# Additive attention of a four-layer tower: four of 32 argument steps of each query tile on GpSimd in place of ScalarE's bias

## Chip, cores and metric

One Trainium2 chip, of which the kernel uses one core; fp32 throughout. The metric is the device time of one execution in microseconds (us).

## The reference

A tower of four layers over 8 sequences of 512 tokens of width 128. The change touches the attention of the third layer, which is additive: for each query i and each key j of a sequence a sum of two 64-wide vectors goes through a tanh.

```python
def _L2_attn_ref(x, Wx, Wt, bt, Wa, ba):
    EPS = 1e-07
    k = x @ Wx
    q = x @ Wt
    h = jnp.tanh(q[:, :, None, :] + k[:, None, :, :] + bt)
    e = jnp.exp(jnp.einsum('bijq,qo->bij', h, Wa) + ba[0])
    s = jnp.sum(e, axis=-1, keepdims=True)
    a = e / (s + EPS)
    v = jnp.einsum('bij,bjd->bid', a, x)
    return v
...
    h = h + _L2_attn_ref(_layernorm(h, axis=-1), ...)
    h = h + _L2_ffn_ref(_layernorm(h, axis=-1), ...)
```

`_L2_ffn_ref` is a mixture of 8 experts of width 256, two per token, and is computed tile by tile behind the attention. The sequences give 8 x 512 x 512 x 64 = 134 million tanh.

## The kernel before

The program has three stages that run one after the other: the first layer, the second layer, and `attention_and_experts_to_mixture` (L2375), which does the third layer and leads into the fourth. Within the last one, the time from about 675 to 1730 us of the span is the attention of the third layer with its experts interleaved. This is the place of the change, and it is called the attention stage here.

**Tiles and steps.** Sequences are handled in four pairs. A pair's two sequences lie one above the other, 64 partitions each, so that one instruction of 128 partitions treats both. `KU` holds the keys' part (512 columns for a pair), `QU` the queries' part with the bias `bt` already added. A query tile `n` is 128 query positions of a pair; there are `COUNT` = 16 tiles. A tile has `CS` = 32 steps, and each step treats `CG` = 4 queries: four arguments of 128x512, one for each query, which is the keys' part plus one column of `QU` (`query(n, step, cc)`). A step's four arguments fill one buffer of 128x2048, `ARG(n, step)`; six such buffers, `NBUF`, go round (four of them in the tiles `KM`, two in `aa_args_and_rf_wgu`).

**Who does what in a step.** VectorE's `arguments` (L2536) writes the four arguments with four tensor-scalar instructions and counts up `arg`. ScalarE's `tanh` waits for `arg` and does the whole buffer in place with one activation of 2048 columns (L2720), then counts up `th`. TensorE's `iteration` waits for `th`, multiplies the buffer with `Wa` in four matmuls of 512 columns (L2871) and counts up `used`, by which the buffer is free. Before a buffer is filled, its writer waits for `used` of the step six back.

**The biased steps.** In four steps of each tile, `BIASED` = (8, 15, 17, 24), VectorE does nothing. ScalarE reads the keys' part itself and adds the query as the activation's bias, with four activations of 512 columns (L2717):

```python
if step in BIASED:
    if n * CS + step >= NBUF:
        act.wait_ge(used.sem, used.at(n, step - NBUF + 1))
    for cc in range(CG):
        last = nc.scalar.activation(ARG(n, step)[:, cc, :], KU[:, i * T:(i + 1) * T], ACT.Tanh, bias=query(n, step, cc))
```

**What runs between the steps.** The order is written out by hand: each engine's `iteration` goes through the 32 steps and, at numbered steps, does pieces of earlier tiles. ScalarE: the exponential of the scores, once per half tile (`score_exp`, L2682), and the experts' gate tanh (`units`, L2710, four a tile). VectorE: the experts' products with PSUM (L2608, L2614), their sum into `h` (L2623), the turned scores out of PSUM (L2541), the attended values (L2552) and the router with its norm (L188 is the norm's scaling, at step 16). TensorE: the transposes, the attended values and the experts. GpSimd: the norm's power -1/2 (`Norm.gpsimd`, L204), one instruction of 128x2 in each tile, which waits for VectorE's `var` (step 14) and for which VectorE's scaling at step 16 waits.

GpSimd's program in this stage before: a memset, the powers of the three norms of the later pairs, then 16 powers for the router (`norm2`), with the two of `norm_c` ahead of the last, and then the next stage's.

In the stages before, GpSimd has other work that the prediction reads: additions and products of SBUF tiles (L331 in the first layer; L1060, L1062 and L1065 in the second) beside VectorE's L464, L470, L1156 and L1214.

## Time and profile before

| | us |
|---|---|
| median of 3 timed runs (2180.07 to 2182.81) | 2180.18 |
| span of the profiled execution, first to last instruction | 2175.6 |
| TensorE busy in the span | 1813.3 (83%) |
| VectorE busy | 1740.1 (80%) |
| ScalarE busy | 1301.0 (60%) |
| GpSimd busy | 302.5 (14%) |

The profile is of one execution, for which the page gives the span and no other time; the median of the timed runs lies 4.6 us over this span. The shares are means over stages with different limits. In the page's forty slices of 54 us ScalarE is at nine tenths or more from the fourteenth to the thirty-first and at one to three in the twelve first, so the shares of the whole say nothing of the attention stage: it has to be read by itself. The mean granted clock of TensorE is 0.921 of full speed over the span, and 1.00 in the middle of the attention stage.

### The profile page before, as it was taken

What the parts mean: (1) busy time and instruction counts of PE and PEld (TensorE: products, weight loads), DVE (VectorE), ACT (ScalarE), POOL (GpSimd) and SP (SyncE); (2) the same over time, 40 slices, a digit from 0 to 9 for tenths busy, and PEclk for the clock granted to TensorE, in tenths of its full rate; (3) what the DMA queues carried; (4) which work ended last, traced back from release to release, by engine and by line L of the source; (5) the groups of instructions that cost most, each with busy time, mean ns of one, the idle gap of its engine ahead of it and who ended that gap; (6) DMA issues with size and microseconds to landing.
All of it is one profiled execution on the core that took longest, in us unless ns stands there. A gap on an engine that the chain in (4) does not pass through costs nothing.

```text
span 2175.6 us, 31530 instructions
## 1 busy us (share of the span) xinstructions
PE 1813.3 (83%) x11836; PEld 945.3 (43%) x11836; DVE 1740.1 (80%) x4785; ACT 1301.0 (60%) x1355; POOL 302.5 (14%) x360
## 2 busy tenths in 40 slices
PE   6999998898766679999999999999999989765920
PEld 3566655676421124444344444344444464433610
DVE  3677558777777789999999999999999989893632
ACT  1222122232226999999999999999999821110410
POOL 6000012100334000000000000000000000056046
PEclk9899999897778999999999999999999999876965
DMA  5501000000001200000000000000000010012732
GB/s 158 204 1 40 1 18 13 2 1 1 0 1 38 74 1 1 1 1 1 1 1 1 1 1 1 1 1 1 1 1 1 1 78 1 0 72 73 231 91 76
DMA packets 45799, 64.97 MB, mean 30 GB/s; under 512 B 7744, under 2 KB 35920, under 8 KB 44880
## 3 DMA queue, kind: packets, MB, share of 16 engines
q1 hardware_dynamic: 39472, 48.25, 6.7%
q0 software_dynamic: 6176, 14.71, 2.4%
q8 instruction: 94, 1.54, 0.3%
q14 instruction: 57, 0.47, 0.1%
HBM read 37.77 MB, written 23.07 MB: 28 GB/s over the span
## 4 chain that ended last, share of the span: by engine, by line
ACT 46%; PE 8%; POOL 5%; issue 4%; DVE 4%; DMA 1%; POOLq 0%; DVEq 0%; SPq 0%
ACT KM L2720 23%; ACT aa_args_and_rf_wgu L2720 12%; ACT KM L2717 5%; POOL KM L2065 3%; POOL queues L2039 3%; ACT ST L2710 2%; ACT aa_args_and_rf_wgu L2717 2%; PE bank L2356 2%; PE bank_pair L1910 1%; ACT t512a L2682 1%; PE bank L2347 1%; PE bank_pair L2368 1%; DVE big L1800 1%; PE bank L2825 1%; PE bank_pair L1919 0%
## 5 line engine op out<-in xcount | busy, mean ns | idle before, releaser
L2720 ACT ACTIVATE KM<-KM 128x2048 f32<-128x2048 f32 x299 | 583.3, 2064 | 8.0 <-DVE KM L2536 8.0
L2536 DVE TENSOR_SCALAR KM<-big 128x512 f32<-128x512 f32 x1196 | 488.7, 478 | 16.8 <-PE bank L2871 10.7
L2871 PE MATMUL bank<-KM,w_a_wa 128*32 128x512 f32 x2736 | 366.7, 611 | 69.0 <-ACT KM L2720 50.8
L204 POOL TENSOR_TENSOR nrstd<-nrstd,minus_half 128x4 f32<-128x4 f32 (+1 forms) x80 | 78.5, 1006 | 1626.7 <-DVE nrstd L181 1626.6
L2720 ACT ACTIVATE aa_args_and_rf_wgu<-aa_args_and_rf_wgu 128x2048 f32<-128x2048 f32 x149 | 299.2, 2065 | 1.5 <-DVE aa_args_and_rf_wgu L2536 1.5
L2536 DVE TENSOR_SCALAR aa_args_and_rf_wgu<-big 128x512 f32<-128x512 f32 x596 | 244.3, 478 | 1.3 <-PE bank L2871 0.8
L2871 PE MATMUL bank<-aa_args_and_rf_wgu,w_a_wa 128*32 128x512 f32 x1360 | 182.4, 612 | 29.3 <-ACT aa_args_and_rf_wgu L2720 20.7
L2825 PEld LDWEIGHTS bank<-rf_wd,ST 128*128 128x128 f32 x992 | 120.4, 191 | 98.2 <-issue 85.6
L2871 PEld LDWEIGHTS bank<-KM,w_a_wa 128*32 128x32 f32 x2736 | 55.2, 108 | 206.3 <-ACT KM L2720 107.8
L2842 PE MATMUL bank_pair<-XT,aa_args_and_rf_wgu 128*128 128x256 f32 x512 | 142.9, 403 | 1.0 <-DVE ST L2608 1.0
L2825 PE MATMUL bank<-rf_wd,ST 128*128 128x128 f32 x992 | 142.8, 287 | 0.4 <-DVE h L2623 0.3
L2834 PE MATMUL bank_pair<-XT,aa_args_and_rf_wgu 128*128 128x256 f32 x512 | 141.9, 400 | 0.0
L2842 PEld LDWEIGHTS bank_pair<-XT,aa_args_and_rf_wgu 128*128 128x128 f32 x512 | 87.3, 189 | 106.4 <-issue 97.7
L2834 PEld LDWEIGHTS bank_pair<-XT,aa_args_and_rf_wgu 128*128 128x128 f32 x512 | 86.9, 189 | 92.2 <-issue 85.5
L2717 ACT ACTIVATE KM<-big 128x512 f32<-128x512 f32 x172 | 116.7, 875 | 0.0
L2608 DVE SCALAR_TENSOR_TENSOR ST<-ST,bank_pair 128x1024 f32<-128x1024 f32 x64 | 77.9, 1216 | 30.8 <-ACT ST L2710 30.8
L2710 ACT ACTIVATE ST<-bank_pair 128x1024 f32<-128x1024 f32 x64 | 74.9, 1171 | 19.4 <-PE bank_pair L2842 19.4
L609 ACT COPY KM<-bank_pair 128x512 f32<-128x512 f32 x32 | 17.2, 593 | 104.2 <-PE bank_pair L769 104.2
L2623 DVE SCALAR_TENSOR_TENSOR h<-bank,rf_w,h 128x128 f32<-128x128 f32 x256 | 77.2, 342 | 1.4 <-PE bank L2825 0.9
L2614 DVE TENSOR_TENSOR ST<-ST,bank_pair 128x1024 f32<-128x1024 f32 x62 | 75.2, 1212 | 0.7 <-PE bank_pair L2834 0.6
L2065 POOL DMA_INDIRECT KM<-results,cc_idx x64 | 60.6, 946 | 103.0 <-DMA results<-KM 83.8
L2162 DVE SCALAR_TENSOR_TENSOR h<-KM,share,h 128x128 f32<-128x128 f32 x64 | 18.2, 347 | 68.7 <-DMA KM<-results,cc_idx 68.7
(446 smaller groups left out, 2904.1 us busy)
## 6 DMA issues: line engine op xcount, KB each, us to landing
queues<-zeros SPq DMA_DIRECT2D x1, 8192.0 KB, 24.3
KM<-queues SPq DMA_DIRECT2D x32, 256.0 KB, 3.8
results<-KM SPq DMA_DIRECT2D x32, 256.0 KB, 3.9
aa_args_and_rf_wgu<-in_w SPq DMA_DIRECT2D x1, 4096.0 KB, 13.9
mf_tv<-in_task_W SPq DMA_DIRECT2D x1, 2048.0 KB, 10.2
la_v<-in_task_W SPq DMA_DIRECT2D x1, 2048.0 KB, 8.5
big<-XN SPq DMA_DIRECT2D x8, 256.0 KB, 2.6
aa_args_and_rf_wgu<-in_wgu SPq DMA_DIRECT2D x1, 2048.0 KB, 8.3
```

Source lines behind the costliest of these rows:

```text
L204: self.nc.gpsimd.tensor_tensor(self.m.nrstd[s][:, 0:self.tiles], self.m.nrstd[s][:, 0:self.tiles], self.m.minus_half[:, 0:self.tiles], ALU ...
L2065: pool.indirect_dma_start(out=BACK[b % 4][:, k, c, :], out_offset=None, in_=m.results, in_offset=bass.IndirectOffsetOnAxis(ap=idx[:, b // ...
L2536: last = nc.vector.tensor_scalar(ARG(n, step)[:, cc, :], KU[:, i * T:(i + 1) * T], q, None, ALU.add)
L2608: nc.vector.scalar_tensor_tensor(TH, TH, 1.0, GATE[:, :, :], ALU.add, ALU.mult).then_inc(a1_sb.sem, 1)
L2623: last = nc.vector.scalar_tensor_tensor(h, OUT(j, v, x)[:, s * D:(s + 1) * D], WT[:, s, e:e + 1], h, ALU.mult, ALU.add)
L2710: nc.scalar.activation(TH, GATE[:, :, :], ACT.Tanh, scale=0.5).then_inc(th_sb.sem, 1)
L2717: last = nc.scalar.activation(ARG(n, step)[:, cc, :], KU[:, i * T:(i + 1) * T], ACT.Tanh, bias=query(n, step, cc))
L2720: last = nc.scalar.activation(ARG(n, step), ARG(n, step), ACT.Tanh)
L2825: last = nc.tensor.matmul(OUT(j, v, x)[:, s * D:(s + 1) * D], AC(j, v)[:, x, o:o + P], wd[:, e, a, :], start=a == 0, stop=a == HB - 1)
L2834: last = nc.tensor.matmul(LIFT[:, x, a * TOK:(a + 1) * TOK], wgu[:, e, 1, a, :], XMT[parity][:, 0:TOK], start=True, stop=True)
L2842: last = nc.tensor.matmul(GATE[:, x, a * TOK:(a + 1) * TOK], wgu[:, e, 0, a, :], XMT[parity][:, 0:TOK], start=True, stop=True)
L2871: last = nc.tensor.matmul(m.bank[g][32 * cc:32 * cc + 32, :], w["a_wa"][:, 30 - 2 * k:62 - 2 * k], ARG(n, step)[:, cc, :], start=k == 0, s ...
```

## The change

GpSimd writes the arguments of four steps of each tile, `POOLED` = (8, 12, 18, 24). It does so with a tensor-scalar of two operations: the query's column is added, and the sum is multiplied by 1.0. No step is biased any more: ScalarE's `tanh` does every step with one activation of 2048 columns, and in the four steps it waits for GpSimd's signal `pooled` in place of `arg`. VectorE skips the four steps of `POOLED` in place of those of `BIASED`. On GpSimd the norm's powers stand between the arguments: a tile's arguments for steps 8 and 12, then the router's power of the tile before, then the arguments for steps 18 and 24.

```diff
@@ -2418,9 +2418,9 @@
     ones_in = sig("ones_in", 0)
     xt_ps, xt_sb, kq_ps, kq_sb, xa_kept = sig("xt_ps", 2), sig("xt_sb", 2), sig("kq_ps", 2), sig("kq_sb", 2), sig("xa_kept", 32)
 
-    BIASED = (8, 15, 17, 24)
-    args_before = lambda step: step - sum(b < step for b in BIASED)
-    arg, th, used = sig("arg", CS - len(BIASED)), sig("th", CS), sig("used", CS)
+    POOLED = (8, 12, 18, 24)
+    args_before = lambda step: step - sum(b < step for b in POOLED)
+    arg, pooled, th, used = sig("arg", CS - len(POOLED)), sig("pooled", len(POOLED)), sig("th", CS), sig("used", CS)
     ex, tr_ps, et, o_ps, den, ha_sb = sig("ex", 2), sig("tr_ps", 2), sig("et", 2), sig("o_ps", 1), sig("den", 2), sig("ha_sb", 2)
 
 
@@ -2515,19 +2515,37 @@
         @block.gpsimd
         def _(pool):
             nc.gpsimd.memset(XA[:, :, D:D + 1], 1.0).then_inc(ones_in.sem, 1)
-            for i in range(1, PAIRS):
-                norm.gpsimd(pool, i - 1)
+            def arguments(n, i, step):
+                if n * CS + step >= NBUF:
+                    pool.wait_ge(used.sem, used.at(n, step - NBUF + 1))
+                for cc in range(CG):
+                    last = nc.gpsimd.tensor_scalar(ARG(n, step)[:, cc, :], KU[:, i * T:(i + 1) * T], query(n, step, cc), 1.0, ALU.add, ALU.mult)
+                last.then_inc(pooled.sem, 1)
+
             for n in range(COUNT):
-                if n == COUNT - 1:
-                    norm_c.gpsimd(pool, 0)
-                norm2.gpsimd(pool, n)
+                if n and n % NC_ == 0:
+                    pool.wait_ge(kq_sb.sem, kq_sb.at(n // NC_ - 1, 2))
+                if n == 0:
+                    norm.gpsimd(pool, 0)
+                for step in POOLED[0:2]:
+                    arguments(n, n // NC_, step)
+                if n:
+                    norm2.gpsimd(pool, n - 1)
+                else:
+                    norm.gpsimd(pool, 1)
+                arguments(n, n // NC_, POOLED[2])
+                if n == 0:
+                    norm.gpsimd(pool, 2)
+                arguments(n, n // NC_, POOLED[3])
+            norm_c.gpsimd(pool, 0)
+            norm2.gpsimd(pool, LAST)
             batch_gpsimd(pool)
             mixture_gpsimd(pool)
 
         @block.vector
         def _(dve):
             def arguments(n, i, step):
-                if step in BIASED:
+                if step in POOLED:
                     return
                 if n * CS + step >= NBUF:
                     dve.wait_ge(used.sem, used.at(n, step - NBUF + 1))
@@ -2710,15 +2728,11 @@
                     nc.scalar.activation(TH, GATE[:, :, :], ACT.Tanh, scale=0.5).then_inc(th_sb.sem, 1)
 
             def tanh(n, i, step):
-                if step in BIASED:
-                    if n * CS + step >= NBUF:
-                        act.wait_ge(used.sem, used.at(n, step - NBUF + 1))
-                    for cc in range(CG):
-                        last = nc.scalar.activation(ARG(n, step)[:, cc, :], KU[:, i * T:(i + 1) * T], ACT.Tanh, bias=query(n, step, cc))
+                if step in POOLED:
+                    act.wait_ge(pooled.sem, pooled.at(n, POOLED.index(step) + 1))
                 else:
                     act.wait_ge(arg.sem, arg.at(n, args_before(step) + 1))
-                    last = nc.scalar.activation(ARG(n, step), ARG(n, step), ACT.Tanh)
-                last.then_inc(th.sem, 1)
+                nc.scalar.activation(ARG(n, step), ARG(n, step), ACT.Tanh).then_inc(th.sem, 1)
 
             def project(i, step):
                 if step == 6:
```

How the instructions stand now. First GpSimd, at the beginning of the attention stage and in its first full tile (`nrstd` is the norm's variance and then its root, `KM0`, `KM1` and `aa_args_and_rf_wgu` hold the buffers, `big` holds the keys' and queries' parts). Before:

```order
L2517 MEMSET big 128x32
L204 TENSOR_TENSOR nrstd0<-nrstd0,minus_half 128x4
L204 TENSOR_TENSOR nrstd1<-nrstd1,minus_half 128x4
L204 TENSOR_TENSOR nrstd0<-nrstd0,minus_half 128x4
L204 TENSOR_TENSOR nrstd1<-nrstd1,minus_half 128x4
L204 TENSOR_TENSOR nrstd0<-nrstd0,minus_half 128x4
L204 TENSOR_TENSOR nrstd1<-nrstd1,minus_half 128x4
L204 TENSOR_TENSOR nrstd0<-nrstd0,minus_half 128x2 x15
```

The 15 last are the router's powers of the first 15 tiles, one behind the other. The same engine in the changed kernel:

```order
L204 TENSOR_TENSOR nrstd0<-nrstd0,minus_half 128x4
L204 TENSOR_TENSOR nrstd1<-nrstd1,minus_half 128x4
L2522 ISA
L2522 TENSOR_SCALAR KM1<-big 128x512 x4
L2522 TENSOR_SCALAR KM0<-big 128x512 x4
L204 TENSOR_TENSOR nrstd0<-nrstd0,minus_half 128x4
L204 TENSOR_TENSOR nrstd1<-nrstd1,minus_half 128x4
L2522 TENSOR_SCALAR KM0<-big 128x512 x4
L204 TENSOR_TENSOR nrstd0<-nrstd0,minus_half 128x4
L204 TENSOR_TENSOR nrstd1<-nrstd1,minus_half 128x4
L2522 TENSOR_SCALAR KM0<-big 128x512 x4
```

Four instructions a step have come in between the powers, and one ISA row stands ahead of the first of them and of no other.

Then ScalarE, late in one tile, around the router's copy (`XT1`). Before:

```order
L2710 ACTIVATE ST0<-bank_pair0 128x1024
L2720 ACTIVATE aa_args_and_rf_wgu<-aa_args_and_rf_wgu 128x2048
L2720 ACTIVATE KM0<-KM0 128x2048
L2717 ACTIVATE KM0<-big 128x512 x4
L2687 COPY XT1<-bank2 128x256
L2720 ACTIVATE KM1<-KM1 128x2048
L2717 ACTIVATE KM1<-big 128x512 x4
```

And now:

```order
L2728 ACTIVATE ST0<-bank_pair0 128x1024
L2735 ACTIVATE aa_args_and_rf_wgu<-aa_args_and_rf_wgu 128x2048
L2735 ACTIVATE KM0<-KM0 128x2048 x2
L2705 COPY XT1<-bank2 128x256
L2735 ACTIVATE KM1<-KM1 128x2048 x2
```

Each group of four activations of 512 columns has become one of 2048 columns, at the same place.

## Rows read from the trace of the kernel before

**Rows 1.** Timeline of ScalarE (start us, length us): one exponential, and eight tiles later.

```profile
853.10 0.71 ACT L2682 ACTIVATE t512a<-bank,w_a_ba 128x512 f32<-128x512 f32 x1
...
1375.80 0.93 ACT L2682 ACTIVATE t512a<-bank,w_a_ba 128x512 f32<-128x512 f32 x1
```

**Rows 2.** Busy us of each engine in this stretch.

```profile
core 0: us, PE busy (x) PEld busy (x) DVE busy (x) ACT busy (x) POOL busy (x), PEclk, DMA share, GB/s
853.10:1375.80 522.70, 493.75 (x3313) 216.93 (x3312) 503.54 (x1319) 522.70 (x418) 6.97 (x8) 1.00 0.00 1
```

**Rows 3.** Groups of ScalarE there (busy us, mean ns | idle before).

```profile
L2720 ACT ACTIVATE KM<-KM 128x2048 f32<-128x2048 f32 x151 | 292.4, 2041 | 0.0
L2720 ACT ACTIVATE aa_args_and_rf_wgu<-aa_args_and_rf_wgu 128x2048 f32<-128x2048 f32 x74 | 147.3, 2039 | 0.0
L2717 ACT ACTIVATE KM<-big 128x512 f32<-128x512 f32 x80 | 53.9, 858 | 0.0
L2717 ACT ACTIVATE aa_args_and_rf_wgu<-big 128x512 f32<-128x512 f32 x48 | 32.4, 859 | 0.0
```

**Rows 4.** Timeline: a whole tanh, a biased step, the next; TensorE's matmuls behind the first.

```profile
1024.39 1.99 ACT L2720 ACTIVATE aa_args_and_rf_wgu<-aa_args_and_rf_wgu 128x2048 f32<-128x2048 f32 x1
1026.19 2.65 ACT L2717 ACTIVATE KM<-big 128x512 f32<-128x512 f32 x4
1028.64 2.00 ACT L2720 ACTIVATE KM<-KM 128x2048 f32<-128x2048 f32 x1
...
1026.42 1.92 PE L2871 MATMUL bank<-aa_args_and_rf_wgu,w_a_wa 128*32 128x512 f32 x16
```

**Rows 5.** Groups of VectorE in the stretch of rows 2.

```profile
L2536 DVE TENSOR_SCALAR KM<-big 128x512 f32<-128x512 f32 x600 | 244.9, 478 | 0.4
L2536 DVE TENSOR_SCALAR aa_args_and_rf_wgu<-big 128x512 f32<-128x512 f32 x296 | 121.3, 479 | 0.2
L2608 DVE SCALAR_TENSOR_TENSOR ST<-ST,bank_pair 128x1024 f32<-128x1024 f32 x32 | 38.9, 1217 | 15.8 <-ACT ST L2710 15.8
L2614 DVE TENSOR_TENSOR ST<-ST,bank_pair 128x1024 f32<-128x1024 f32 x32 | 38.8, 1211 | 0.0
L2623 DVE SCALAR_TENSOR_TENSOR h<-bank,rf_w,h 128x128 f32<-128x128 f32 x128 | 38.6, 342 | 0.0
L2541 DVE COPY t512c<-bank 128x512 f32<-128x512 f32 x16 | 10.9, 680 | 0.0
L188 DVE TENSOR_SCALAR XN<-h,nmv,nrstd 128x128 f32<-128x128 f32 x16 | 4.7, 338 | 0.0
```

**Rows 6.** GpSimd: memset (group), then tensor-tensors (ns min/median/max, first and last start).

```profile
L1044 POOL MEMSET big<- 128x512 f32 x4 | 1.9, 527 | 5.3 <-POOLq L53 5.3
...
L331 POOL TENSOR_TENSOR h<-h,mf_ln x8: 1299/1386/1403, 278.0 to 356.5; 128x512 f32<-128x512 f32 x8
L1060 POOL TENSOR_TENSOR KM<-KM x32: 719/727/732, 574.8 to 671.1; 128x256 f32<-128x256 f32 x32
L1062 POOL TENSOR_TENSOR KM<-KM x32: 457/458/462, 575.6 to 671.9; 128x128 f32<-128x128 f32 x32
```

**Rows 7.** Timeline: VectorE's tensor-scalars beside GpSimd's; then L464, ns min/median/max.

```profile
277.98 1.40 POOL L331 TENSOR_TENSOR h<-h,mf_ln 128x512 f32<-128x512 f32 x1
278.09 1.38 DVE L464 TENSOR_SCALAR XN<-h,mf_mean,mf_rstd 128x128 f32<-128x128 f32 x1
...
279.55 1.39 POOL L331 TENSOR_TENSOR h<-h,mf_ln 128x512 f32<-128x512 f32 x1 [0.16 <-DVE XN L464]
279.65 1.37 DVE L470 TENSOR_SCALAR mf_gb<-w_ones,mf_gate_first,w_gate_row 128x128 f32<-128x128 f32 x1
...
L464 DVE TENSOR_SCALAR XN<-h,mf_mean,mf_rstd x16: 332/335/1377, 276.3 to 332.4; 128x128 f32<-128x128 f32 x16
```

**Rows 8.** Timeline and source: a VectorE tensor-tensor with both inputs in SBUF.

```profile
579.94 0.73 POOL L1060 TENSOR_TENSOR KM<-KM 128x256 f32<-128x256 f32 x1
579.97 0.84 DVE L1156 TENSOR_TENSOR be_gates<-be_gates,be_colsum 128x128 f32<-128x128 f32 x1
...
L1156 DVE TENSOR_TENSOR be_gates<-be_gates,be_colsum x16: 274/292/844, 503.1 to 610.3; 128x128 f32<-128x128 f32 x16
```

**Rows 9.** Timeline: a VectorE instruction with an input in PSUM.

```profile
583.25 0.73 POOL L1060 TENSOR_TENSOR KM<-KM 128x256 f32<-128x256 f32 x1
583.46 0.25 DVE L1214 SCALAR_TENSOR_TENSOR h<-bank,be_weights,h 128x128 f32<-128x128 f32 x1
```

**Rows 10.** Timeline: the router's power, and an argument instruction that starts within it.

```profile
1035.87 0.87 POOL L204 TENSOR_TENSOR nrstd<-nrstd,minus_half 128x2 f32<-128x2 f32 x1 [64.50 <-DVE nrstd L181]
1036.22 0.48 DVE L2536 TENSOR_SCALAR KM<-big 128x512 f32<-128x512 f32 x1
```

## Prediction

> **What bounds the kernel now.** I first cut the attention stage into query tiles. ScalarE's exponential of the first half of a tile's scores comes once per tile; it starts at 853.10 us and again, eight tiles later, at 1375.80 us [rows 1], so a tile takes 522.70 / 8 = 65.34 us. The busy time of each engine in exactly this stretch is the view that matters [rows 2]: ScalarE 522.70 of 522.70 us, which is never idle; VectorE 503.54 us, or 62.94 a tile; TensorE 493.75 us, or 61.7 a tile; GpSimd 6.97 us, under 0.9 a tile. ScalarE sets the pace, and VectorE stands only 2.40 us a tile behind it. Whatever ScalarE is given back, at most 2.40 us a tile of it can reach the end while VectorE's work is as it is. The sixteen tiles are the only part of the program that the change touches.
>
> **What ScalarE is given back.** The groups of ScalarE's instructions [rows 3] show 225 tanh of 2048 columns and 128 of 512 columns (4 steps x 4 instructions x 8 tiles). How long they hold the engine is read from starts, since neighbours overlap. A whole tanh starts at 1024.39 and what follows at 1026.19: 1.80 us. The four biased ones start at 1026.19 and the next at 1028.64: 2.45 us [rows 4]. A step that turns from biased to whole saves 0.65 us, four a tile save 2.6 us, and ScalarE would need 65.34 - 2.6 = 62.7 us a tile. That is just under VectorE's 62.94, so VectorE becomes the bound even if nothing is added to it. The gain is then capped at 16 x 2.40 = 38 us.
>
> **What VectorE does.** The same 28 steps of arguments as before: four steps were skipped before and four are skipped now, only others (12 and 18 in place of 15 and 17). 0 us of instructions. Of its idle time, 15.8 of 19.2 us in eight tiles is spent at L2608 on ScalarE's tanh of the gate [rows 5]; once VectorE is the late one, this wait goes, and the idle time with it. So I take its 62.94 us as the floor.
>
> **What GpSimd gets, and its price.** 16 instructions of 128x512 a tile, 256 in all, between SBUF and SBUF. No such instruction with one tensor input is in the trace, so I bound one. Below: a memset of 128x512 takes 0.527 us [rows 6], and it reads nothing. Above: a tensor-tensor of 128x512 takes 1.386 us [rows 6], and it reads two tensors. The tensor-tensors of 256 and 128 columns, 0.727 and 0.458 us [rows 6], give 2.10 ns a column over 0.189 us; with one tensor to read I halve the slope: 0.189 + 512 x 1.05 ns = 0.73 us. I take 0.73, nearer the memset, because both stream one tensor in one direction.
>
> The Trainium skill (GPSIMD Engine Reference, 4.1 Engine selection) says that GpSimd's elementwise work with one input runs at roughly line rate; by that the instruction would be near the memset's row, and the sum would be the lower end below.
>
> **What these 16 cost VectorE.** This is the term that decides. At 277.98 us GpSimd starts a tensor-tensor of 1.40 us, and VectorE's tensor-scalar L464, which starts at 278.09, takes 1.38 us; the next pair is 1.39 and 1.37 us [rows 7]. The median of L464 is 0.335 us [rows 7]. It ends about 0.08 us behind GpSimd's end: it waited for the whole GpSimd instruction. A VectorE tensor-tensor with both inputs in SBUF did so too, 0.84 us in place of 0.29, beside a GpSimd instruction of 0.73 us [rows 8]. VectorE's work with an input in PSUM did not: L1214 took 0.25 us wholly within a GpSimd instruction of 0.73 us [rows 9]. The argument instructions L2536 are of the first sort: SBUF to SBUF, 478 ns for 512 columns where the copy L2541 of 512 columns out of PSUM needs 680 [rows 5].
>
> The Trainium skill (SBUF — State Buffer, two separate sides) puts it as an exclusive lock on a port pair that both engines share, held for the whole instruction by whoever is first: a VectorE instruction in a two-port mode, or a GpSimd one. The trace agrees with it at [rows 7, 8]. It speaks against this change; without it the sum would be the rival that is faster.
>
> Now the size. VectorE lost 1.38 - 0.335 = 1.04 us to a GpSimd instruction of 1.40, and 0.84 - 0.29 = 0.55 us to one of 0.73: the GpSimd instruction's length less 0.36 and less 0.18, because part of VectorE's own work fits beside it. I take less 0.2, so 0.53 us for one of 0.73 us. It is lost only where VectorE wants to do arguments or the norm's scaling: (244.9 + 121.3 + 4.7) / 503.54 = 74% of its busy time [rows 2, 5]. The other quarter is work with PSUM in pieces of 0.27 to 1.2 us; I let it hide 60% of what falls on it, which makes the factor 0.74 + 0.26 x 0.4 = 0.84. Per tile: 16 x 0.53 x 0.84 = 7.1 us. VectorE then needs 62.94 + 7.1 = 70.1 us, 4.7 us more than a tile takes today, and 16 tiles cost **+76 us**. ScalarE (62.7) and TensorE (61.7) fit under it.
>
> **The other edits.** (a) ScalarE's tanh of steps 8, 12, 18 and 24 now waits for GpSimd. GpSimd may start when the step six back has been used, and ScalarE needs the result five steps after that, some 5 x 65.34 / 32 = 10 us by the pace now, less about 2 us until TensorE has used the buffer (it works off two steps behind a tanh in 1.92 us, [rows 4]). Four instructions of 0.73 and their waits for VectorE take 4 us. Cost 0; without cover it would come in at over 2 us an instruction. (b) GpSimd's power for the router's norm (0.87 us, [rows 10]) now stands behind the arguments of step 12, and ahead of those of step 18. VectorE needs it at its step 16, well after step 12's arguments are made, and step 18's buffer isn't free earlier. Cost 0; if it is late, VectorE stands at L188, with the arguments of steps 17 on queued behind. (c) Ahead of the first of the new instructions stands one ISA row more on GpSimd. No trace shows its price; it is paid once, within the 8 steps before the first result is wanted. 0 us, and 10 at most. (d) No DMA is moved, and SP has nothing new.
>
> **Sum.** Span 2175.6 + 76 = 2252 us. The median of the timed runs, 2180.18, lies 4.6 us over the profiled span; with it the forecast is **2256 us**. Ends of the unknown price: at 0.527 us an instruction VectorE loses 0.33 x 0.84 x 16 = 4.4, a tile takes 67.4, +2.0 x 16 = +32, 2212 us. At 1.386 us it loses 1.19 x 0.84 x 16 = 16.0, a tile takes 78.9, +13.6 x 16 = +217, 2397 us.
>
> **Rivals.**
> 1. *Faster: VectorE does not pay for GpSimd.* The point is the loss per GpSimd instruction: below 2.40 / 16 = 0.15 us VectorE keeps under today's pace. For it: the power instruction of 0.87 us leaves the argument instruction that starts within it at 0.48 us, unstretched [rows 10], so a GpSimd instruction need not hold VectorE all its time; and GpSimd might slip its 16 x 0.73 = 12 us into the 16 us a tile in which VectorE works on PSUM. Against it: the power reads two columns, the new instructions 512, like those of [rows 7]; and in [rows 7] GpSimd's instruction ran ahead of a VectorE instruction that stood right behind it, and did not let VectorE first work off what it had. Then VectorE bounds at 62.94 and half a microsecond of idle time: -1.9 x 16 = -30, 2150 us. Chance 0.11.
> 2. *A GpSimd instruction costs like a tensor-tensor or more*, 1.1 us and up: 0.9 x 0.84 x 16 = 12 us and up a tile, 75.0 us, +155 and up to +217 us, 2335 to 2400 us. For it: on GpSimd all arithmetic in the trace is of this price per column, and the new instruction does two operations. Against: one tensor less to read. Chance 0.12.
> 3. *GpSimd is late and ScalarE waits.* VectorE's runs of arguments could hold GpSimd off until over 2 us go by per instruction; each of four steps would then stop ScalarE for what exceeds 8 us, say 2 us: 8 a tile on ScalarE's 62.7 is 70.7, +86 us, 2266 us, the same time with another waiter. Chance 0.04.
> 4. *The two cancel*: a loss of 0.12 to 0.18 us an instruction, 2180 us within 0.2%. Nothing in the rows gives so small a loss. Chance 0.04.
>
> My forecast has 0.69, with a range of its own from 2205 to 2320 us. The range that should hold 8 in 10 goes from 2190 (a small loss) to 2330 (an instruction of 1.1 us) and leaves out rival 1, rival 4 and most of rival 2's upper part. 0.2%, about 4.4 us, is what a measurement of this kernel can tell from no change. Faster by over that is rival 1, 0.11; within it rival 4, 0.04; slower all the rest, 0.85.
>
> **What would show it.** A tile of about 70 us between ScalarE's exponentials; VectorE busy close to all the time; the argument instructions no longer all near 478 ns [rows 5] but some stretched to about 0.9 us, always beside a GpSimd instruction; ScalarE idle for some 7 us a tile, ended by VectorE's arguments; 256 GpSimd instructions of about 0.73 us. The forecast is wrong if argument instructions beside GpSimd stay at 0.48 us, if ScalarE still has no idle time, or if its idle time is ended by GpSimd.

## The result and the profile after

The median of 20 timed runs is 2185.49 us (2180.93 to 2187.94), beside 2179.83 us for 20 runs of the kernel before on the same chip. The ratio is 1.0022, with a 95% interval of 1.0013 to 1.0031: slower by 5.7 us, where I had forecast 76. The span of the profiled execution grew from 2175.6 to 2183.1 us.

The page of the kernel after, span and part 1 (share of the span):

```profile
span 2183.1 us, 31599 instructions
...
PE 1812.2 (83%) x11836; PEld 945.0 (43%) x11836; DVE 1775.9 (81%) x4785; ACT 1264.3 (58%) x1163; POOL 584.1 (27%) x616
```

Busy us of each engine in eight tiles of the attention stage, cut by the same exponential (L2700 now) as [rows 1, 2]:

```profile
core 0: us, PE busy (x) PEld busy (x) DVE busy (x) ACT busy (x) POOL busy (x), PEclk, DMA share, GB/s
859.90:1384.10 524.20, 492.40 (x3313) 218.00 (x3313) 520.89 (x1322) 504.73 (x321) 144.09 (x136) 1.00 0.00 1
```

A tile takes 524.20 / 8 = 65.53 us, 0.19 more than before. The roles have changed: VectorE is busy 65.11 us a tile and has 0.4 left, ScalarE is busy 63.09 (forecast 62.7) and stands idle 2.4. Groups of VectorE, ScalarE and GpSimd in this stretch (busy us, mean ns | idle before, and what ended it), to be read beside [rows 3, 5]:

```profile
L2554 DVE TENSOR_SCALAR KM<-big 128x512 f32<-128x512 f32 x596 | 252.0, 496 | 0.4
L2554 DVE TENSOR_SCALAR aa_args_and_rf_wgu<-big 128x512 f32<-128x512 f32 x302 | 127.3, 494 | 0.2
L2626 DVE SCALAR_TENSOR_TENSOR ST<-ST,bank_pair 128x1024 f32<-128x1024 f32 x32 | 38.9, 1216 | 0.0
L188 DVE TENSOR_SCALAR XN<-h,nmv,nrstd 128x128 f32<-128x128 f32 x16 | 8.6, 579 | 0.0
L2607 DVE TENSOR_TENSOR rf_e<-rf_t_v 128x2 f32<-128x2 f32 x8 | 4.3, 536 | 0.3
...
L2708 ACT ACTIVATE rf_e<-rf_e 128x2 f32<-128x2 f32 x8 | 1.6, 204 | 14.7 <-DVE rf_e L2607 14.7
...
L2522 POOL TENSOR_SCALAR KM<-big 128x512 f32<-128x512 f32 x88 | 92.3, 1065 | 228.2 <-PE bank L2885 228.2
L2522 POOL TENSOR_SCALAR aa_args_and_rf_wgu<-big 128x512 f32<-128x512 f32 x40 | 42.7, 1083 | 127.2 <-PE bank L2885 127.2
```

The wait of L2608 [rows 5], now L2626, is gone. The argument instructions have grown by 15 to 18 ns on average, not by hundreds. And it is **GpSimd that is slow**: 1.07 us an instruction on average. By origin, its instructions are:

```profile
L2522 POOL TENSOR_SCALAR KM<-big x176: 683/692/11731, 686.8 to 1717.9; 128x512 f32<-128x512 f32 x176
L2522 POOL TENSOR_SCALAR aa_args_and_rf_wgu<-big x80: 683/689/3587, 765.1 to 1652.4; 128x512 f32<-128x512 f32 x80
...
who waited for it (us, times):
  ACT KM L2735: 6.9, 2
```

(min/median/max ns.) The price of one is 0.69 us, near the 0.73 of the prediction, and the median is nearly the least value: over half are not disturbed at all. Single ones take 3.6 or 11.7 us. The timeline shows what those are (start us, length us, adjacent equal instructions as one row). GpSimd's group for step 8 beside VectorE in one tile:

```profile
1091.67 3.26 DVE L2554 TENSOR_SCALAR KM<-big 128x512 f32<-128x512 f32 x8
1091.90 5.59 POOL L2522 TENSOR_SCALAR KM<-big 128x512 f32<-128x512 f32 x4 [28.69 <-PE bank L2885]
1094.83 0.61 DVE L2641 SCALAR_TENSOR_TENSOR h<-bank,rf_w,h 128x128 f32<-128x128 f32 x2
1095.35 1.22 DVE L2626 SCALAR_TENSOR_TENSOR ST<-ST,bank_pair 128x1024 f32<-128x1024 f32 x1
1096.48 0.61 DVE L2641 SCALAR_TENSOR_TENSOR h<-bank,rf_w,h 128x128 f32<-128x128 f32 x2
1097.00 0.69 DVE L2559 COPY t512c<-bank 128x512 f32<-128x512 f32 x1
```

VectorE's eight argument instructions take 3.26 us, 0.40 from one start to the next, as if nobody were beside them. GpSimd's first instruction starts among them and ends at 1095.48, 3.59 us later, when VectorE has gone over to PSUM; the three others, 0.69 us each, lie beside VectorE's work with PSUM. VectorE lost nothing to this group. The group for step 12 is the other kind:

```profile
1101.10 2.47 DVE L2554 TENSOR_SCALAR aa_args_and_rf_wgu<-big 128x512 f32<-128x512 f32 x6
1101.54 4.92 POOL L2522 TENSOR_SCALAR KM<-big 128x512 f32<-128x512 f32 x4 [4.05 <-PE bank L2885]
1103.47 0.17 DVE L2564 TENSOR_SCALAR aa_sum<-bank 128x2 f32<-128x2 f32 x1
...
1104.52 2.60 DVE L2554 TENSOR_SCALAR KM<-big 128x512 f32<-128x512 f32 x4
```

Again the first one waits for the end of the run, but the last two meet VectorE's next four argument instructions, which take 2.60 us where 3 x 0.40 + 0.48 = 1.67 is their due: 0.93 lost to two. Step 18's group stretches the two L188 behind it, to 0.58 us each on average from 0.34. Step 24's group stands beside the end of a run and the router's small instructions:

```profile
1059.30 2.02 DVE L2554 TENSOR_SCALAR KM<-big 128x512 f32<-128x512 f32 x4
1059.78 3.42 POOL L2522 TENSOR_SCALAR aa_args_and_rf_wgu<-big 128x512 f32<-128x512 f32 x4 [9.61 <-PE bank L2885]
...
1062.01 0.54 DVE L2607 TENSOR_TENSOR rf_e<-rf_t_v 128x2 f32<-128x2 f32 x1
...
1062.86 0.37 DVE L1700 TENSOR_SCALAR rf_t_place<-rf_t_i 128x4 f32<-128x4 uint32 x1
```

The four arguments take 2.02 us in place of 1.67, L2607 takes 0.54 in place of 0.16, L1700 0.37 in place of 0.17. So a tile loses nothing at step 8, 0.9 us at step 12, 0.5 at step 18 and 0.9 at step 24, 2.3 us in all.

At the beginning of the stage the same thing is extreme. GpSimd's first group, for step 8 of the first tile:

```profile
686.80 13.87 POOL L2522 TENSOR_SCALAR KM<-big 128x512 f32<-128x512 f32 x4 [2.74 <-PE bank L2885]
...
687.61 3.25 DVE L2554 TENSOR_SCALAR aa_args_and_rf_wgu<-big 128x512 f32<-128x512 f32 x8
690.77 4.83 DVE L2554 TENSOR_SCALAR KM<-big 128x512 f32<-128x512 f32 x12
695.52 3.26 DVE L2554 TENSOR_SCALAR aa_args_and_rf_wgu<-big 128x512 f32<-128x512 f32 x8
698.69 1.45 DVE L167 BATCH_NORM_STATS2 nstat<-h 128x6 f32<-128x128 f32 x7
```

One GpSimd instruction of 11.73 us, the second of the group, stood behind 28 of VectorE's, and ScalarE waited for the group (its 6.9 us above). What ended the wait is not PSUM here: VectorE turned to L167, which reads `h` in SBUF, and its first seven took 1.45 us, each about the 0.28 us that L167 takes in every tile. So it is the end of the run of arguments that lets GpSimd in, and not every instruction of VectorE that reads SBUF collides with it. From VectorE's first argument instruction of the stage to the first exponential it is 50.6 us now and was 46.8.

So the 7.5 us between the spans are: 1.9 ahead of the stage, where nothing was changed; 3.8 in its beginning; some 0.19 x 15 = 2.9 in the tiles; and a rest of about -1. The last exponential comes 10.3 us later than before (1741.0 and 1730.7), so the tiles outside the eight cost some 2 us more than this and what lies behind the stage took 3 us less, though nothing was changed there.

### The profile page after: what moved, and what is told of

The parts are those of the page before. It is cut to its first block, busy times and chain, and to the rows that moved or that the text cites. A ratio compares the mean times of both kernels' runs of the same rounds, so it can differ in the third digit from the quotient of the medians.

```text
span 2183.1 us, 31599 instructions
## 1 busy us (share of the span) xinstructions
PE 1812.2 (83%) x11836; PEld 945.0 (43%) x11836; DVE 1775.9 (81%) x4785; ACT 1264.3 (58%) x1163; POOL 584.1 (27%) x616
## 2 busy tenths in 40 slices
DMA packets 45800, 64.97 MB, mean 30 GB/s; under 512 B 7744, under 2 KB 35920, under 8 KB 44880
## 4 chain that ended last, share of the span: by engine, by line
PE 27%; ACT 18%; DVE 14%; POOL 7%; issue 3%; DMA 0%; POOLq 0%; DVEq 0%
ACT KM L2735 11%; PE bank L2885 9%; ACT aa_args_and_rf_wgu L2735 5%; DVE KM L2554 4%; PE bank L2839 3%; PE bank_pair L2856 3%; POOL KM L2065 3%; POOL queues L2039 3%; PE bank_pair L2848 2%; DVE aa_args_and_rf_wgu L2554 2%; PE bank L2356 2%; PE bank L2794 1%; PE bank_pair L1910 1%; ACT ST L2728 1%; POOL KM L2522 1%
## 5 line engine op out<-in xcount | busy, mean ns | idle before, releaser
L2735 ACT ACTIVATE KM<-KM 128x2048 f32<-128x2048 f32 x342 | 632.2, 1905 | 14.9 <-DVE KM L2554 8.0
L2554 DVE TENSOR_SCALAR KM<-big 128x512 f32<-128x512 f32 x1192 | 504.3, 497 | 11.7 <-PE bank L2885 6.2
L2735 ACT ACTIVATE aa_args_and_rf_wgu<-aa_args_and_rf_wgu 128x2048 f32<-128x2048 f32 x170 | 318.3, 1905 | 2.0 <-DVE aa_args_and_rf_wgu L2554 2.0
L2522 POOL TENSOR_SCALAR KM<-big 128x512 f32<-128x512 f32 x176 | 197.0, 1135 | 454.6 <-PE bank L2885 454.6
L2554 DVE TENSOR_SCALAR aa_args_and_rf_wgu<-big 128x512 f32<-128x512 f32 x600 | 254.1, 495 | 3.5 <-PE bank L2885 3.1
L2522 POOL TENSOR_SCALAR aa_args_and_rf_wgu<-big 128x512 f32<-128x512 f32 x80 | 81.1, 1029 | 227.5 <-PE bank L2885 227.5
L2626 DVE SCALAR_TENSOR_TENSOR ST<-ST,bank_pair 128x1024 f32<-128x1024 f32 x64 | 77.9, 1217 | 5.0 <-ACT ST L2728 5.0
L2641 DVE SCALAR_TENSOR_TENSOR h<-bank,rf_w,h 128x128 f32<-128x128 f32 x256 | 77.5, 346 | 1.4 <-PE bank L2839 0.9
L2728 ACT ACTIVATE ST<-bank_pair 128x1024 f32<-128x1024 f32 x64 | 64.8, 1013 | 23.6 <-PE bank_pair L2856 23.5
```

The lines of the kernel that those rows point to most:

```text
L2522: last = nc.gpsimd.tensor_scalar(ARG(n, step)[:, cc, :], KU[:, i * T:(i + 1) * T], query(n, step, cc), 1.0, ALU.add, ALU.mult)
L2554: last = nc.vector.tensor_scalar(ARG(n, step)[:, cc, :], KU[:, i * T:(i + 1) * T], q, None, ALU.add)
L2626: nc.vector.scalar_tensor_tensor(TH, TH, 1.0, GATE[:, :, :], ALU.add, ALU.mult).then_inc(a1_sb.sem, 1)
L2641: last = nc.vector.scalar_tensor_tensor(h, OUT(j, v, x)[:, s * D:(s + 1) * D], WT[:, s, e:e + 1], h, ALU.mult, ALU.add)
L2728: nc.scalar.activation(TH, GATE[:, :, :], ACT.Tanh, scale=0.5).then_inc(th_sb.sem, 1)
L2735: nc.scalar.activation(ARG(n, step), ARG(n, step), ACT.Tanh).then_inc(th.sem, 1)
```

## The experiments

**Theory A.** The mechanism of the prediction is right (VectorE and GpSimd exclude each other, VectorE becomes the bound), but a GpSimd instruction that comes in during VectorE's run of arguments is mostly kept out until VectorE turns to other work, mostly with PSUM, so most of its work costs VectorE nothing. **Rivals:** the order of the work between VectorE and ScalarE sets the tile, and GpSimd is beside the point (C); nobody is kept out, and the two always take turns (E). The letters are those of the expectations, and each run has its own. In e1_preload theory A also holds that the first tile's trouble comes from the ISA row, and its rival B that GpSimd only waits there for VectorE.

The yardstick for all runs is VectorE's busy time a tile against that of a run with no GpSimd arguments, e2_none. Each step that VectorE has fewer is taken as 4 x 0.40 = 1.6 us, by the timeline above.

### e1_preload, e2_none: the parts alone

e1_preload is the changed kernel with one tiny instruction of the new form, and a memset and a wait ahead of it, in GpSimd's first block:

```diff
+ nc.gpsimd.tensor_scalar(m.early_out[:, :], m.early_in[:, 0:4], m.early_in[:, 4:5], 1.0, ALU.add, ALU.mult)
```

> The changed kernel, and one tiny GpSimd tensor-scalar in the program's first block, so that the library row that stood ahead of the first argument instruction comes at the program's start. Theory A: of the 7.5 us by which the span grew, the steady tiles make 15 x 0.19 = 3 us and the rest is paid once in the first tile, where the first argument instruction took 11.7 us and ScalarE waited 6.9 us for GpSimd. Then this kernel has a span of some 2177 to 2179 us, a first exponential at 721 to 722 us as before the change (727.0 with it), no argument instruction over 5 us, and the tiles stay at 65.5 us. Rival B: the 11.7 us are a wait for VectorE's runs or for a semaphore and not the load; then they stay where they are, and the span too (2183).

2185.84 us, ratio 1.0027 (1.0018 to 1.0036); a tile 65.56 us. The ISA row is gone from the stage, but the first exponential stays at 727.0, as in the changed kernel, and GpSimd's first long instruction is 11.73 us again. Theory A missed here (it wanted 721 to 722, and no argument instruction over 5 us) and rival B held: the row has no part in it, and GpSimd waits for VectorE's run.

e2_none leaves the arguments of the four steps out altogether, GpSimd's waits for `used` with them. ScalarE waits for `used` in place of `pooled` and takes the tanh of what the buffer holds, so the four steps' scores are not the reference's. GpSimd's part of the edit:

```diff
-                for cc in range(CG):
-                    last = nc.gpsimd.tensor_scalar(ARG(n, step)[:, cc, :], ...)
-                last.then_inc(pooled.sem, 1)
+                return
```

> The changed kernel without GpSimd's argument instructions: in steps 8, 12, 18 and 24 nothing writes the arguments, ScalarE takes the tanh of what the buffer holds (so these steps' scores are left out of the computation). Theory A: VectorE bounds the tile and loses 2.2 to 2.4 us of it to GpSimd; without GpSimd it needs 62.9 us plus at most 0.5 idle, a tile is 63.2 to 63.5 us, ScalarE is idle for 0.5 us of it, and the span is 2183.1 - 5 (load) - 15 x 2.2 = 2143 to 2150 us. Rival C: the order of the work between VectorE and ScalarE (ScalarE waits 14.7 of its 19.5 idle us at the router's exponential for VectorE) sets the tile, and GpSimd is beside the point: the tile stays at 65 us or over and the span at 2173 or over.

2146.72 us, ratio 0.9838 (0.9815 to 0.986). Busy times in eight tiles, columns as above:

```profile
853.47:1359.46 505.99, 492.32 (x3316) 217.12 (x3312) 502.67 (x1321) 503.78 (x321) 8.97 (x8) 1.00 0.00 1
```

VectorE 62.83, ScalarE 62.97, a tile 63.25. Theory A had 63.2 to 63.5, and rival C, which had 65 or over, is out. It is also the 2150 us of the prediction's rival 1, so the other terms hold within 0.3 us: ScalarE gets 65.34 - 62.97 = 2.4 us back, and VectorE's floor is 62.83. ScalarE is still the busier of the two by 0.1 us. The GpSimd instructions as they stand cost 65.53 - 63.25 = 2.28 us a tile, and VectorE's share of that is (520.89 - 502.67) / 8 = 2.28 us: **0.14 us for each of 16**, in place of 0.45. It is also the sum of the places above, 2.3 us.

### e6_scratch, e7_twice, e11_one_operation: more GpSimd

e6_scratch is the kernel before, with its biased steps, and 16 GpSimd instructions a tile whose results go to spare tiles and are used by no one:

```diff
+                    last = nc.gpsimd.tensor_scalar(ASIDE[cc], KU[:, i * T:(i + 1) * T], query(n, step, cc), 1.0, ALU.add, ALU.mult)
```

> The kernel before, with its biased steps, and GpSimd's 16 argument instructions a tile beside it, which write to spare tiles that nobody reads. Theory A: VectorE's 62.9 us a tile become 65.1 to 65.3 with the loss to GpSimd, which just fits under ScalarE's 65.34: tile 65.3 to 65.6 us, the time within 0.2% of before. This would show that the change moved the bound from one engine to the other by an equal amount. Rival C (GpSimd costs nothing, the order is what sets the tile): VectorE's busy time stays at 62.9 us a tile.

2194.44 us, ratio 1.0066 (1.0041 to 1.0091), a tile 66.33. VectorE 65.63, against 62.94 in the kernel before, so it lost 0.17 each. Theory A missed on all three numbers. VectorE came out above ScalarE's 65.47, both engines have idle time (0.7 and 0.9 us; nearly all of ScalarE's is at the router's exponential, behind VectorE), and a tile is longer than either needs. That this is a hand-over like the one below is not tested in this kernel.

e7_twice does each GpSimd argument twice, once to a spare tile, 32 a tile:

```diff
+                for cc in range(CG):
+                    nc.gpsimd.tensor_scalar(ASIDE[cc], KU[:, i * T:(i + 1) * T], query(n, step, cc), 1.0, ALU.add, ALU.mult)
```

> The changed kernel with GpSimd doing each argument instruction twice, first into a spare tile and then into the buffer: 32 instructions a tile in place of 16. Theory A: VectorE loses 2.2 to 2.5 us per 16, so 4.5 to 5 us a tile for 32, or more if the waits leave less of GpSimd in VectorE's PSUM time: tile 67.7 to 70 us, span 2220 to 2255 us. By my prediction's price (0.45 us an instruction) it would be 62.9 + 14.2 = 77 us a tile. ScalarE may also wait for GpSimd, since eight instructions a step need 5.5 us and a wait of up to 3.5 us for a run, against some 8.

2271.86 us, ratio 1.0422 (1.0394 to 1.045), a tile 71.73:

```profile
868.10:1441.97 573.87, 511.62 (x3320) 224.87 (x3312) 570.48 (x1321) 508.36 (x321) 228.73 (x264) 0.95 0.00 1
```

VectorE 71.31 and lost 8.5 us, or 0.27 for each of 32. The second 16 cost 6.2 us, near three times the first: what finds room beside PSUM work is nearly free, what doesn't is paid. My upper end of 70 was too low. ScalarE did wait for GpSimd, 23.7 us in the whole stage, but VectorE sets the tile.

e11_one_operation has the changed kernel's arguments without the product with one:

```diff
- ..., query(n, step, cc), 1.0, ALU.add, ALU.mult)
+ ..., query(n, step, cc), None, ALU.add)
```

> The changed kernel with GpSimd's arguments in the form of one operation (add, no product with one). By bout 6 of e5_bouts an instruction takes 1.55 us in place of 0.69, so 16 are 24.8 us a tile, over the 16 us in which VectorE works on PSUM. Theory A: the price counts, since what doesn't fit into that time is paid in turns: VectorE loses 9 to 14 us a tile or ScalarE waits for GpSimd, tile 71 to 78 us, total 2275 to 2390, ratio 1.04 to 1.10. Theory B: the one-operation form is slow only in the bout (its destination or its source), and the stage keeps 65.5 us a tile: ratio 1.00.

2246.16 us, ratio 1.031 (1.0286 to 1.0335), a tile 69.79: under theory A's 71 to 78, but in its direction, and far from theory B's 65.5. Busy times in eight tiles, then two groups of ScalarE there:

```profile
865.54:1423.86 558.32, 507.64 (x3308) 222.91 (x3312) 554.94 (x1322) 506.83 (x321) 257.19 (x136) 0.97 0.00 1
```

```profile
L2735 ACT ACTIVATE KM<-KM 128x2048 f32<-128x2048 f32 x171 | 316.9, 1903 | 14.4 <-POOL KM L2522 13.1 <-DVE KM L2554 0.8
L2735 ACT ACTIVATE aa_args_and_rf_wgu<-aa_args_and_rf_wgu 128x2048 f32<-128x2048 f32 x86 | 160.9, 1903 | 5.9 <-POOL aa_args_and_rf_wgu L2522 5.3 <-DVE aa_args_and_rf_wgu L2554 0.3
```

The same 16 instructions cost VectorE 6.5 us a tile, 0.41 each, and now ScalarE does wait for GpSimd, 18.4 us in eight tiles. The product with 1.0, which computes nothing, is worth 2246 - 2185 = 61 us.

### e5_bouts, e12_arrivals, e16_arrivals_spread: the two engines by themselves

e5_bouts puts bouts behind the changed kernel's work: VectorE does 12 or 24 instructions of one shape and GpSimd comes in with four to six. A bout is, cut:

```diff
+ for k in range(12):
+     last = nc.vector.tensor_scalar(V(k), src[:, :], q, None, ALU.add)
...
+ for k in range(4):
+     last = nc.gpsimd.tensor_scalar(G(k), src[:, :], q, 1.0, ALU.add, ALU.mult)
```

> The changed kernel, and behind its end six bouts between VectorE and GpSimd on spare tiles. GpSimd always does tensor-scalars of 128x512, SBUF to SBUF, with two operations. (1) VectorE runs 12 tensor-scalars of 128x512, SBUF to SBUF; GpSimd starts four after the second. (2) VectorE runs 24 of 128x128; GpSimd starts four after the second. (3) GpSimd runs six; VectorE starts 12 of 128x512 after the first. (4) VectorE runs 12 of 128x512 whose input is in PSUM; GpSimd starts four after the second. (5) As 1, but with a copy of 16 columns out of PSUM after every fourth. (6) GpSimd alone, four with one operation and four with two. Theory A (a run of VectorE's keeps GpSimd out until VectorE turns to PSUM; once GpSimd has the port, the two take turns): 1: GpSimd's first takes 4 to 5 us and ends 0.7 us after VectorE's run, VectorE all at 0.48. 3: VectorE's first waits, then turns of 0.83 us each. 4: GpSimd 0.69 and VectorE unstretched. 5: GpSimd gets in at the first copy, so after at most four instructions. 2: by the rows of L464 before, GpSimd gets in after one or two. Rival E (whoever asks next gets the port, so they always take turns): 1 and 2 show turns from GpSimd's start, its first in 1 takes under 1.2 us. On 6 I expect 0.69 us with two operations and no more than 0.1 us of difference with one.

Timeline of bouts 1, 4 and 6 (L3039 has one operation, L3043 two):

```profile
2183.32 6.09 DVE L2976 TENSOR_SCALAR big<-zeros,minus_half 128x512 f32<-128x512 f32 x11 [4.27 <-PEq L53]
2184.30 3.65 POOL L3009 TENSOR_SCALAR KM<-zeros,minus_half 128x512 f32<-128x512 f32 x4 [8.14 <-DVE big L2976]
...
2204.17 7.99 DVE L2993 TENSOR_SCALAR big<-bank,minus_half 128x512 f32<-128x512 f32 x12
2205.77 2.69 POOL L3027 TENSOR_SCALAR KM<-zeros,minus_half 128x512 f32<-128x512 f32 x4 [4.68 <-DVE big L2993]
...
2219.32 6.19 POOL L3039 TENSOR_SCALAR KM<-zeros,minus_half 128x512 f32<-128x512 f32 x4 [2.66 <-DVE KTOK L3004]
2225.60 2.69 POOL L3043 TENSOR_SCALAR KM<-zeros,minus_half 128x512 f32<-128x512 f32 x4
```

Where both work from SBUF they go in turns: eleven of VectorE's take 6.09 us in place of 10 x 0.40 + 0.48 = 4.48, so each of four GpSimd instructions costs **0.40 us**. Where VectorE reads PSUM, GpSimd's four take 2.69 us, exactly what they take alone, and VectorE's twelve keep their pace. One operation costs 6.19 / 4 = 1.55 us against 2.69 / 4 = 0.67, where I had expected at most 0.1 us of difference. In bout 2 four of VectorE's instructions of 128 columns were stretched to 0.70 us from 0.275, so they lost as much as those of 512; in bout 3, with GpSimd ahead, the two went in turns too. But theory A fell in bouts 1 and 5: GpSimd was not kept out, it got in after one VectorE instruction, and in bout 5 ahead of the first copy. In the bouts rival E describes it, in the stage it does not.

e12_arrivals and e16_arrivals_spread asked what decides that. e12 puts 0 to 7 satisfied waits (for a count that has long been reached) ahead of GpSimd's first instruction; e16 shifts VectorE's run instead, by a piece of 32 to 480 columns ahead of it; both repeat some bouts with a satisfied wait every four VectorE instructions:

```diff
+ if b >= 8 and k and k % 4 == 0:
+     dve.wait_ge(ok, k // 4)
```

> Twelve bouts behind the changed kernel's work: VectorE does 16 argument instructions in one run, and GpSimd comes in behind the fourth with 0 to 7 satisfied waits ahead of its first instruction (bouts 9 to 12 repeat delays 0 to 3 with a satisfied wait on VectorE every four instructions, as in the stage). Theory A: whether GpSimd gets the port after one VectorE instruction (first GpSimd instruction about 1.2 us) or only at the end of the run (3 to 5 us) is set by where within a VectorE instruction it arrives, so both kinds are seen, and equal arrivals give equal results. Theory B: it's set by the wait every four instructions: bouts 1 to 8 are all alike (1.2 us, as in e5_bouts), 9 to 12 all long. Theory C: all twelve get in after one or two instructions, and what keeps GpSimd out in the stage is something else.

> In e12_arrivals all twelve came in at the same point of a VectorE instruction, since satisfied waits took no time. Here 16 bouts in which GpSimd starts at a fixed time and VectorE's run of 16 argument instructions is shifted against it by an instruction of 32 to 480 columns in steps of 64 (about 50 ns each); bouts 9 to 16 repeat these with satisfied waits every four instructions. Theory A: the point of arrival decides, both kinds are seen (first GpSimd instruction 0.7 to 1.3 us or 3 to 6 us), and bouts of equal shift agree. Theory C: all get in within 1.6 us, and what keeps GpSimd out for 7 to 28 instructions in the stage is something that these bouts lack.

GpSimd's first instruction of each bout, by origin, in e12 and in e16:

```profile
L2993 POOL TENSOR_SCALAR KM<-zeros,minus_half x12: 1165/1172/1173, 2184.9 to 2266.3; 128x512 f32<-128x512 f32 x12
```

```profile
L2992 POOL TENSOR_SCALAR KM<-zeros,minus_half x16: 953/1069/1317, 2185.6 to 2306.3; 128x512 f32<-128x512 f32 x16
```

e12's delays took no measurable time, so its twelve arrivals were one and the same; all it shows is that a satisfied wait in VectorE's run changes nothing. In e16 the arrivals differ, and in all 16 GpSimd was in within 1.32 us. Theory C is left: what keeps GpSimd out behind 5 to 28 instructions in the stage is something that these bouts lack.

### e13_gate: one group moved in time

GpSimd begins step 24 only after VectorE's L1703, just ahead of two L2641 and L2626 (L2643 and L2628 in this kernel):

```diff
+                if n:
+                    pool.wait_ge(top.step.sem, top.step.at(n - 1, top.STEPS))
                 arguments(n, n // NC_, POOLED[3])
```

> The changed kernel with one wait more: GpSimd begins the arguments of step 24 only when VectorE has ended the router's places (L1703). In the profile of the changed kernel this group stood beside VectorE's argument instruction (0.84 in place of 0.48), L2607 (0.54 in place of 0.16) and L1700 (0.37 in place of 0.17), about 0.9 us a tile; behind L1703 stand two L2641 and L2626 out of PSUM, 1.9 us. Theory A: the loss is a matter of what VectorE does while GpSimd holds the port, and VectorE sets the pace, so a tile falls by what is saved: VectorE 64.3 to 64.7 us of own time, tile 64.7 to 65.1 in place of 65.52, 6 to 13 us in all, ratio 0.996 to 0.999. Theory B: the instructions find other victims (argument instructions behind L2626), the sum of 0.15 us each stays: tile 65.4 to 65.6, ratio 1.002.

2186.34 us, ratio 1.0028 (1.001 to 1.0046), a tile 65.39, VectorE 64.97: 0.14 us saved, where theory A wanted 0.4 to 0.8. Two timelines show why, VectorE's and then GpSimd's:

```profile
1064.28 0.60 DVE L2643 SCALAR_TENSOR_TENSOR h<-bank,rf_w,h 128x128 f32<-128x128 f32 x2
1064.83 1.22 DVE L2628 SCALAR_TENSOR_TENSOR ST<-ST,bank_pair 128x1024 f32<-128x1024 f32 x1
1065.97 2.41 DVE L2556 TENSOR_SCALAR aa_args_and_rf_wgu<-big 128x512 f32<-128x512 f32 x4
...
1064.45 2.85 POOL L2522 TENSOR_SCALAR aa_args_and_rf_wgu<-big 128x512 f32<-128x512 f32 x4 [12.46 <-DVE rf_t_oh L1703]
```

The router's small instructions are undisturbed (L1700 0.17 us again), but a group of four lasts 2.7 us and VectorE's piece of PSUM work 1.7. The rest falls on the four arguments behind it, 2.41 us in place of 1.67. Theory B describes it better: the loss found another victim.

### e3_p2b2, e4_p5b1, e8_p4b2, e10_p4b1: other mixes

All have e1's instruction and both kinds of step, each by its own list:

```diff
-    POOLED = (8, 12, 18, 24)
+    POOLED, BIASED = (12, 18), (8, 24)                 # e3_p2b2
+    POOLED, BIASED = (7, 12, 18, 23, 28), (2,)         # e4_p5b1
+    POOLED, BIASED = (8, 12, 18, 24), (3, 28)          # e8_p4b2
+    POOLED, BIASED = (8, 12, 18, 24), (15,)            # e10_p4b1
```

> Two steps on GpSimd (12, 18), two biased on ScalarE (8, 24), the library row early. Theory A, by a balance: ScalarE 62.75 + 2 x 0.65 = 64.05 us a tile; VectorE 62.94 + 2 x 0.6 lost + 0.4 idle = 64.5 us. Tile 64.1 to 64.7 us, span 2175.6 - 16 x 0.9 = 2159 to 2166, so 0.4 to 0.8% faster than before the change. Rival C: mixing gives nothing, a tile of 65.3 to 65.5 us, the time within 0.2%.

> Five steps on GpSimd (7, 12, 18, 23, 28), one biased on ScalarE (2), so six and not four are taken from VectorE; the library row early. Theory A: ScalarE 62.75 + 0.65 = 63.4 us a tile; VectorE 62.94 - 2 x 1.58 + 5 x 0.6 + 0.4 = 63.2 us. Tile 63.4 to 64.2 us, span 2146 to 2158, 0.8 to 1.3% faster than before. Rival D: GpSimd with 20 instructions and their waits for VectorE's runs comes late (steps five apart leave it some 8 us a step), ScalarE waits for it, and the tile is 65 us or more.

> GpSimd makes the arguments of steps 8, 12, 18 and 24, as in the change, and steps 3 and 28 are biased on ScalarE, so six steps are off VectorE. Theory A by what the runs so far show: ScalarE 63.0 + 2 x 0.65 = 64.3 us a tile; VectorE 62.8 - 2 x 1.58 + 16 x 0.2 = 62.9 plus 0.4 to 0.7 idle. Tile 64.3 to 64.6 us, 0.4 to 0.7% faster than before, like the kernel with five and one (64.7). If hand-overs cost more than the busier engine shows, it stays at 64.7 or above.

> GpSimd 8, 12, 18, 24 as in the change, and one biased step, 15, which lies between ScalarE's gate tanh and the router's exponential, where VectorE falls behind. VectorE's own time by the counts: 65.1 in the changed kernel less four argument instructions of 0.41 is 63.5 us. ScalarE's: 62.98 (e2_none) plus 0.65 is 63.6 us. Theory A (the loss to the port stays 0.15 us an instruction and the place of the biased step is right): tile 63.8 to 64.2, total 2157 to 2164, ratio about 0.990. Theory B (fewer VectorE arguments make GpSimd's instructions fall on others, as in e4_p5b1, 0.24 us each): VectorE 64.9, tile 65.0 to 65.4, ratio about 0.998.

Measured (busy times a tile from eight tiles; the loss is VectorE's, against 62.83 less 1.6 for each step that it has under 28):

| run | us | ratio (95%) | tile | VectorE | ScalarE | loss each |
|---|---|---|---|---|---|---|
| e3_p2b2 | 2173.96 | 0.9967 (0.995 to 0.9983) | 65.18 | 64.48 | 64.17 | 0.21 |
| e4_p5b1 | 2169.32 | 0.9956 (0.994 to 0.9971) | 64.77 | 64.35 | 63.65 | 0.24 |
| e8_p4b2 | 2201.42 | 1.0091 (1.0071 to 1.0111) | 66.48 | 62.30 | 64.29 | 0.17 |
| e10_p4b1 | 2172.16 | 0.9964 (0.9945 to 0.9983) | 64.83 | 64.41 | 63.63 | 0.20 |

Three beat both kernels; e4_p5b1 has the lowest median, 0.44% under the kernel before, but the three intervals overlap. None reached the tile of its theory A. In e3_p2b2, e4_p5b1 and e10_p4b1 VectorE needs 0.3, 1.6 and 0.9 us more than I expected, as the loss an instruction isn't a constant: over all runs with 8 to 20 of the two-operation form a tile it is 0.14 to 0.24. In e4_p5b1 nobody waited for GpSimd, so its rival D is out. e8_p4b2 is the surprise: VectorE needs no more than expected, and yet it is slower than the other mixes and than both kernels, with **no engine busy all the time**.

### e9_hand_over, e14_exp21, e15_gate_and_bias: where a wait is a cause

In e8_p4b2 two waits are large in the groups of ScalarE and VectorE:

```profile
L2711 ACT ACTIVATE rf_e<-rf_e 128x2 f32<-128x2 f32 x8 | 1.6, 204 | 13.8 <-DVE rf_e L2610 13.8
...
L2629 DVE SCALAR_TENSOR_TENSOR ST<-ST,bank_pair 128x1024 f32<-128x1024 f32 x32 | 38.9, 1216 | 30.1 <-ACT ST L2731 30.1
```

Each engine waits for the other once a tile: VectorE up to 3.6 us for the gate's tanh in one part, and is then 1.7 us late for the router's exponential in another. e9_hand_over puts that exponential one step later in ScalarE's order; e14_exp21 does the same to the changed kernel; e15_gate_and_bias is e10_p4b1 with both this and e13's wait:

```diff
-    NORM, TURN_X, COPY_X, ROUTE, LOGITS, E2, EXP, SHARES = 13, 13, 15, 16, 22, 23, 20, 27
+    NORM, TURN_X, COPY_X, ROUTE, LOGITS, E2, EXP, SHARES = 13, 13, 15, 16, 22, 23, 21, 27
```

> The mix of e8_p4b2 (GpSimd 8, 12, 18, 24; biased 3, 28) with one number changed: ScalarE's exponential of the router stands at its step 21 in place of 20. In e8_p4b2 each steady tile showed ScalarE idle 1.84 us at this exponential (it waits for VectorE's L2610) and VectorE idle 3.62 us at L2629 (it waits for ScalarE's gate tanh), with 64.3 us of own time on ScalarE and 62.45 on VectorE. Theory A: the two waits hold each other up, because the hand-over at step 20 asks VectorE to be ahead by more than it can be at that place. Then a step's delay (2.0 us) frees ScalarE: tile 64.4 to 64.7 us in place of 66.4, total 2165 to 2172, ratio about 0.994. Theory B: the time comes from the port, and where a wait ends changes nothing: tile 66.2 to 66.6, ratio 1.007 to 1.010.

> The changed kernel with ScalarE's router exponential at step 21 in place of 20, the one number of e9_hand_over. There ScalarE's idle 1.84 us a tile at it went. Theory A: in the changed kernel VectorE has no idle time (0.43 us a tile between its instructions), so ScalarE's wait is where VectorE's lateness shows, not a cause: it moves to another place, tile 65.4 to 65.6 us, ratio 1.001 to 1.003. Theory B: the wait costs of itself, as in e8_p4b2: tile 64 to 64.8, ratio 0.99 to 0.995.

> The mix of e10_p4b1 (GpSimd 8, 12, 18, 24; biased 15) with the wait of e13_gate and the exponential of e14_exp21. Theory A (savings add up where VectorE sets the pace, down to ScalarE's 63.64 + 0.3): VectorE 64.4 less 0.8 is 63.6, tile 63.9 to 64.3, ratio 0.989 to 0.993, faster than every version so far. Theory B (the losses only move): tile 64.7 to 64.9, ratio 0.996.

e9_hand_over: 2178.84 us, ratio 0.9996 (0.9978 to 1.0014), a tile 64.76. By one number it is 23 us faster than e8_p4b2, or 21 by the two ratios, each of which is against the kernel before on the same chip. The same two groups:

```profile
L2711 ACT ACTIVATE rf_e<-rf_e 128x2 f32<-128x2 f32 x8 | 1.5, 194 | 0.0
...
L2629 DVE SCALAR_TENSOR_TENSOR ST<-ST,bank_pair 128x1024 f32<-128x1024 f32 x32 | 38.8, 1212 | 17.0 <-ACT ST L2731 17.0
```

ScalarE sets the pace again (64.29 of 64.76), and the tile is near theory A's 64.4 to 64.7 and far from theory B's 66.2 to 66.6. Its total stayed over the 2165 to 2172 expected: the first exponential comes at 726.0 us, 4.7 later than in the kernel before, and the last at 1730.6, where it was before. What the eight tiles gain is lost at the beginning of the stage and in the tiles outside them.

e14_exp21: 2184.74 us, ratio 1.0021 (1.0007 to 1.0035), a tile 65.58. The exponential's wait went here too, and 1.7 us a tile turned up ahead of the gate's tanh L2728 (0.3 in the changed kernel) and 0.5 ahead of L2735:

```profile
L2728 ACT ACTIVATE ST<-bank_pair 128x1024 f32<-128x1024 f32 x32 | 32.6, 1018 | 13.7 <-PE bank_pair L2856 13.6
```

With VectorE busy throughout, ScalarE's wait was only where that shows: theory A.

e15_gate_and_bias: 2173.89 us, ratio 0.998 (0.9964 to 0.9995), a tile 64.70, VectorE 64.28. Theory B: what the wait saves at one place is lost at another, and it isn't faster than e10_p4b1 or e4_p5b1.

## Why the prediction was wrong

- **ScalarE gets 2.6 us a tile back, VectorE becomes the bound at 62.94: right in the changed kernel.** e2_none measured 62.97 and 62.83, so ScalarE got 2.4 back, and "even if nothing is added to it" did not hold by 0.1 us; in the changed kernel ScalarE is the one that waits, as forecast, though 2.4 us and not 7.
- **0.73 us a GpSimd instruction: right**, 0.69. By the Trainium skill (GPSIMD Engine Reference, 4.1 Engine selection) an elementwise operation with one input is roughly at line rate; the form with two operations, 0.67 us from start to start in e5_bouts, agrees, and the form with one, 1.55 us there, does not. The measurement decides.
- **What one collision costs: near.** I took 0.53 us; the bouts show 0.40, and the two of step 12's group cost 0.93 together. Some argument instructions were stretched to 0.91 us, as forecast, but the median stayed at 0.48. The Trainium skill (SBUF — State Buffer, SBUF: two separate sides) calls the shared port pair a lock that one of the two holds for a whole instruction. The bouts agree: turns while both do tensor-scalars in SBUF, no loss for either when VectorE reads PSUM.
- **The failed step is the factor 0.84 that turned a collision's cost into an average.** It spread GpSimd's instructions evenly over VectorE's time and let PSUM work hide a part of those that fell on it. With 0.45 us forecast and 0.14 measured (e2_none against the changed kernel), and 0.40 to 0.53 for a collision, the factor is about 0.3. The traces show where it goes: at steps 8 and 12 a group's first instruction is kept out of VectorE's run and ends when the run is over, which puts the next ones beside other work, and the losses left at single places of the tile add up to the 2.3 us. That the keeping out makes the loss small is read from these places; no run takes it away. GpSimd paid with 0.38 us of waiting an instruction, which nobody minded, as ScalarE needs its result 10 us later. The prediction took from [rows 7] that GpSimd "did not let VectorE first work off what it had". There GpSimd's instruction had started ahead of VectorE's; the rows say nothing of a GpSimd instruction that comes into a run. The sum with 0.14: 62.83 + 2.28 + 0.4 = 65.5 us a tile, which is what was measured.
- **Rival 4 (the two cancel, 0.12 to 0.18 us) came closest**, with 0.22% measured just outside its 0.2%, and I gave it 0.04 with "Nothing in the rows gives so small a loss". The parts were there: 16 us a tile of PSUM work for 12 of GpSimd's, which rival 1 named, and an argument instruction unstretched in [rows 10]. Rival 1's condition, under 0.15 us, was met too, but not its time: VectorE's 65.11 us are under the old tile of 65.34, and 0.4 us of idle time bring the tile over it.
- **Who pays: incomplete.** The prediction counted the arguments and the norm's scaling L188, and 40% of what falls on PSUM work. L188, L2607 and L1700 make 1.1 us of the 2.2 us a tile by which VectorE's busy time grew; the last two it had not named, and the PSUM work paid next to nothing.
- **Edit (a), cost 0: right in the steady tiles, wrong in the first**, where ScalarE waited 6.9 us for GpSimd. Edit (b), cost 0: right, VectorE has no idle time at L188. Edit (c): e1_preload finds no price for the ISA row.

**Open:** what decides whether GpSimd is kept out or taken in. In the stage both occur at fixed places of every tile (3.59 us at step 8, 2.59 at step 12, 1.26 at step 24), and bouts with other sources, other places of arrival and waits never showed the first kind. The stage's own buffers and changing query columns were not tried in bouts. So the size of the loss can be read from a trace here, but not forecast for a new order.

## What to carry to other kernels

An instruction that shares a resource with a busy engine costs by where it falls, not by its length times a share: lay its group beside the neighbour's timeline, and count how many meet work that needs the resource. Here the first that fit into the neighbour's other work were cheap (0.14 us each of 16), the next were not (0.39 each of the second 16). Two engines' busy times say nothing of whether their order in a tile fits: where neither is busy all the time and each waits once a tile for the other, one hand-over moved by a step can be worth more (over 20 us here) than the work that was moved. And where another engine is busy throughout, a wait of the engine beside it is a symptom: taken away at one place, it came back at others (e14_exp21).

## What the runs showed of the hardware

- GpSimd's tensor-scalar of 128x512 with one operation takes 1.55 us and with two, the second a product with 1.0, 0.67 to 0.69 us; 16 a tile of the slower kind cost the kernel 61 us.
- A GpSimd instruction that starts in a run of VectorE's SBUF work can stand behind all of it: 28 instructions, 11.73 us. In bouts the same pair went in turns, 0.83 us a pair.
- Beside GpSimd a VectorE tensor-tensor of 128x2 with SBUF inputs took 0.54 us in place of 0.16, and a tensor-scalar of 128x128 0.70 in place of 0.275: small instructions lose about as much as an argument instruction of 128x512 (0.40 to 0.47 us).
- VectorE's L167 (BATCH_NORM_STATS2, from SBUF) took 0.28 us beside GpSimd and 0.27 to 0.29 in the kernel before, and L1697 (FIND_INDEX8, from SBUF) 0.15 and 0.16: these are not stretched.
